# Attention masks formed by ScalarE as positive amounts that are subtracted, in a four-layer graph network kernel

**Profiler page.** One profiled execution on the slowest core, in us unless ns is written; L12 is line 12 of the kernel. 1 busy time (PEld: TensorE's weight loads), 2 busy tenths in 40 slices (PEclk: granted clock), 3 DMA queues, 4 the chain that ended last, 5 costly groups with the idle time before them and its releaser, 6 DMA issues.

```text
span 2172.4 us, 44933 instructions
## 1 busy us (share of the span) xinstructions
PE 1959.6 (90%) x14885; PEld 1792.2 (82%) x14885; DVE 1643.6 (76%) x5344; ACT 1543.3 (71%) x4018; POOL 1056.8 (49%) x1229
## 2 busy tenths in 40 slices
PE   4999899988999899998999889998999989999756
PEld 3899888978898888988889788988889888898533
DVE  7765878777787877778787777778777787877674
ACT  3776696866879577885868668695777868686363
POOL 2546644455445654456444654446544564455200
PEclk8999999999999999999999999999999999999766
DMA  3201010110001101010101100011110111001011
GB/s 113 93 21 30 6 45 21 58 35 24 26 21 64 30 32 35 26 59 13 45 21 53 40 25 26 21 61 33 32 35 26 40 30 45 21 37 34 21 40 39
DMA packets 69437, 79.98 MB, mean 37 GB/s; under 512 B 4348, under 2 KB 59716, under 8 KB 69188
## 3 DMA queue, kind: packets, MB, share of 16 engines
q1 hardware_dynamic: 68800, 76.58, 11.1%
q10 hardware_dynamic: 388, 0.29, 0.1%
HBM read 68.21 MB, written 8.65 MB: 35 GB/s over the span
## 4 chain that ended last, share of the span: by engine, by line
PE 42%; ACT 26%; DVE 17%; issue 7%; POOL 4%; DMA 1%; ACTq 0%; POOLq 0%; DVEq 0%
PE ps L1435 13%; ACT u L899 7%; PE ps L1454 7%; PE ps L1288 5%; PE ps L1416 3%; PE ps L1469 3%; ACT gf L929 3%; DVE u L1064 3%; ACT L929 3%; ACT z L905 3%; PE ps L1303 2%; PE ps L1375 2%; PE ps L1417 2%; POOL gl L774 2%; ACT gh L941 2%
## 5 line engine op out<-in xcount | busy, mean ns | idle before, releaser
L774 POOL TENSOR_TENSOR gl<-gf,gh 128x512 fp32r<-128x512 f32 x384 | 521.3, 1360 | 536.8 <-ACT gh L941 533.9
L929 ACT ACTIVATE gf<-ps,cols 128x256 f32<-128x256 f32 x768 | 311.8, 482 | 80.0 <-PE ps L1435 78.7
L1435 PE MATMUL ps<-hTh,W1h 128*128 128x256 f32 x1536 | 337.2, 302 | 16.8 <-issue 12.7
L1435 PE MATMUL ps<-hTh,W1l 128*128 128x256 f32 x1536 | 317.6, 289 | 0.0
L1435 PE MATMUL ps<-hTl,W1h 128*128 128x256 f32 x1536 | 317.3, 289 | 0.0
L1454 PE MATMUL ps<-W2h,gh 128*128 128x258 f32 x1536 | 271.8, 300 | 3.3 <-ACT gh L941 1.8
L1435 PEld LDWEIGHTS ps<-hTh,W1h 128*128 128x128 f32 x1536 | 245.2, 197 | 22.9 <-issue 17.3
L1469 PE MATMUL ps<-W2h,gl 128*128 128x258 f32 x1536 | 253.5, 296 | 4.6 <-POOL gl L774 4.6
L1454 PE MATMUL ps<-W2l,gh 128*128 128x258 f32 x1536 | 248.0, 284 | 0.0
L1435 PEld LDWEIGHTS ps<-hTh,W1l 128*128 128x128 f32 x1536 | 245.9, 196 | 0.0
L1435 PEld LDWEIGHTS ps<-hTl,W1h 128*128 128x128 f32 x1536 | 245.5, 196 | 0.2 <-POOL hTl L751 0.2
(11 more groups left out here) (225 smaller groups left out, 4309.9 us busy)
## 6 DMA issues: line engine op xcount, KB each, us to landing
u<-target_rows SPq DMA_DIRECT2D x60, 512.0 KB, 4.1
xc<-in_x_dram SPq DMA_DIRECT2D x64, 128.0 KB, 3.7
xt<-in_x_dram SPq DMA_DIRECT2D x16, 512.0 KB, 4.5
out_dram<-V SPq DMA_DIRECT2D x15, 512.0 KB, 3.2
u<-in_L_gnn_W_dram SPq DMA_DIRECT2D x12, 512.0 KB, 3.8
adjM<-in_adj_dram SPq DMA_DIRECT2D x32, 128.0 KB, 2.2
adjT<-in_adj_dram SPq DMA_DIRECT2D x15, 256.0 KB, 4.0
xc<-target_rows SPq DMA_DIRECT2D x4, 512.0 KB, 4.3
```

The costliest lines, as they stand in the source:

```text
L774: pool.tensor_tensor(gl[:, (FP * o + p) % NS, :], gf[:, (FP * o + p) % NG, :], gh[:, (FP * o + p) % NS, :].bitcast(F32), ALU.subtract).the ...
L929: i = act.activation(gf[:, (FP * o + p) % NG, c * CM:(c + 1) * CM], ps[:, FF1 + p % 2, c * CM:(c + 1) * CM], ACT.Gelu, bias=b1T[:, l, 2 * ...
L1435: ins = pe.matmul(ps[:, FF1 + p % 2, c % 2 * CM:(c % 2 + 1) * CM], w[:, l, k, c * P:(c + 1) * P], v[s % 2][:, k, :], start=(i == 0 and k = ...
```

**Timings so far.**

| What | Value |
|---|---|
| Time, median of 3 (range) | 2177.06 us (2172.4 to 2178.13) |
| Profiled execution, its own time | 2174.12 us |
| Its span in the profile | 2172.4 us |
| TensorE (PE) busy | 1959.6 us, 90% |
| VectorE (DVE) busy | 1643.6 us, 76% |
| ScalarE (ACT) busy | 1543.3 us, 71% |
| GpSimd (POOL) busy | 1056.8 us, 49% |
| Chain that ended last | PE 42%, ACT 26%, DVE 17%, issue 7%, POOL 4% |
| Mean granted TensorE clock | 0.954 |

**Task.**

```python
# layer 0, three rounds, with the diagonal always allowed
mask = adjacency_matrix.astype(jnp.float32) + jnp.eye(n, dtype=jnp.float32) > 0
scores = jnp.where(scores >= 0, scores, 0.2 * scores)
scores = jnp.where(mask, scores, -jnp.inf)
attn = jax.nn.softmax(scores, axis=-1)
...
# layer 1, one head          # layer 2, eight heads
e = jnp.where(adj == 0, MASK_VAL, e)
...
scores = jnp.where(mask, scores, NEG_INF)      # mask = (A > 0)
```

**Change tried.** ScalarE forms both masks in one activation, Relu(1e30 - 1e30 * adj), which is 1e30 or 0. The small mask still goes through GpSimd's product with the off-diagonal tile. TensorE multiplies the masks by a minus identity, and VectorE subtracts the large one. The small mask is at place 167 in ScalarE's order (GpSimd's product moves to 168), and the large one moves from place 0 to place 370 of the tail.

```diff
-M_LN0, M_LN0_RS, M_Z0, M_MASK = 44, 145, 252, 167
+M_LN0, M_LN0_RS, M_Z0, M_MASK, M_DIAG = 44, 145, 252, 167, 168
+G1_MASK = 370
...
+            pool.memset(amount[:, :], -MASKED).then_inc(i_pool.sem, 1)
+            pool.memset(minusb[:, :], 0.0).then_inc(i_pool.sem, 1)
...
-                pool.wait_ge(*adjM_loaded(c.n0, 1))
-                if c.post:
-                    pool.wait_ge(*s_filled(c.before, 1))
-                carry_waits()
-                pool.tensor_scalar(neg0[c.s][:, :, :], adjM[:, :, :], 0, MASKED, ALU.is_le,
-                                   ALU.mult).then_inc(neg_part.sem, 1)
                 pool.wait_ge(*neg_part(c.n0, 1))
...
-                if h == M_MASK and c.new:
+                if h == M_DIAG and c.new:
                     mask0(c)
...
-                if h == 0:
-
-                    pool.wait_ge(*w.adjT_loaded(q, 1))
-                    if not w.first(it, r):
-                        pool.wait_ge(*w.o_filled(Seg(it, 2, r - 1), 2))
-                    carry_waits()
-                    pool.tensor_scalar(w.neg1[:, :, :], w.adjT[:, :, :], 0, MASKED, ALU.is_le,
-                                       ALU.mult).then_inc(w.neg1_ready.sem, 1)
...
+                if h == M_MASK and c.new:
+
+                    act.wait_ge(*adjM_loaded(c.n0, 1))
+                    if first_segment(c):
+                        act.wait_ge(*i_ident(0, 3 + LX))
+                    if c.post:
+                        act.wait_ge(*s_filled(c.before, 1))
+                    act.activation(neg0[c.s][:, :, :], adjM[:, :, :], ACT.Relu, scale=MASKED,
+                                   bias=amount[:, 0:1]).then_inc(neg_part.sem, 1)
...
+                if h == G1_MASK:
+                    act.wait_ge(*w.adjT_loaded(q, 1))
+                    if w is work[0]:
+                        act.wait_ge(*i_ident(0, 3 + LX))
+                    if not w.first(it, s):
+                        act.wait_ge(*w.o_filled(Seg(it, 2, s - 1), 2))
+                    act.activation(w.neg1[:, :, :], w.adjT[:, :, :], ACT.Relu, scale=MASKED,
+                                   bias=amount[:, 0:1]).then_inc(w.neg1_ready.sem, 1)
...
-                                                     ALU.add, ALU.add)
+                                                     ALU.add, ALU.subtract)
...
-                pe.matmul(ps[:, bank, 0:n * P], identb[:, :], neg[:, :, :].rearrange("p g n -> p (g n)"),
+                pe.matmul(ps[:, bank, 0:n * P], minusb[:, :], neg[:, :, :].rearrange("p g n -> p (g n)"),
```

More of the change, by code:

```diff
@@ L154, in build @@
         identb = sb("identb", [P, P], BF16)
+        minusb = sb("minusb", [P, P], BF16)
+        amount = sb("amount", [P, 1])
         offdiag = sb("offdiag", [P, P], BF16)
@@ L698, in _ @@
             pool.memset(epsG[:, :], EPS).then_inc(i_pool.sem, 1)
-            pool.wait_ge(*i_pool(0, 5))
+            pool.memset(amount[:, :], -MASKED).then_inc(i_pool.sem, 1)
+            pool.memset(minusb[:, :], 0.0).then_inc(i_pool.sem, 1)
+            pool.wait_ge(*i_pool(0, 7))
             eyes = [resI[:, k, 2:P + 2] for k in range(LX)]
-            for t, fill in [(identb[:, :], 1.0), (offdiag[:, :], 0.0)] + [(e, 1.0) for e in eyes]:
+            for t, fill in [(identb[:, :], 1.0), (minusb[:, :], -1.0), (offdiag[:, :], 0.0)] + [(e, 1.0) for e in eyes]:
                 pool.affine_select(out=t, in_=t, compare_op=ALU.not_equal, fill=fill,
                                    base=0, pattern=[[-1, P]], channel_multiplier=1).then_inc(i_ident.sem, 1)
-            pool.wait_ge(*i_ident(0, 2 + LX))
+            pool.wait_ge(*i_ident(0, 3 + LX))
             def carry_waits():
@@ L1210, in init @@
                 if (o, h) == (-1, 312):
-                    dve.wait_ge(*i_ident(0, 2 + LX))
+                    dve.wait_ge(*i_ident(0, 3 + LX))
                     dve.wait_ge(*i_tabs(0, i_tabs.per))
@@ L1502, in init @@
                     pe.wait_ge(*i_w3(0, KC))
-            pe.wait_ge(*i_ident(0, 2 + LX))
+            pe.wait_ge(*i_ident(0, 3 + LX))
             pe.wait_ge(*i_colrows(0, i_colrows.per))
```

**Effect.** About level: a run takes 0.43% less time than it did.

The changed kernel takes 2168.88 us (median of 6 runs, 2164.64 to 2170.69) where the kernel before took 2177.10 us (2172.40 to 2180.93) beside it: 8.2 us less. The ratio is 0.9957, with a 95% interval of 0.9943 to 0.9972. The profiled execution itself took 2169.03 us, with a span of 2167.3 us against 2172.4 us before.

What follows compares the result with a forecast made beforehand. TensorE was busy for 90% of the span, and no single engine was said to wait for the masks. From 2177 us, 5 returned by VectorE and 1 charged for ScalarE gave 2173 us, range 2161 to 2184.

Steps and rivals of the forecast that it cites:

- the class that was given 0.33: The outcome of the changed kernel being faster by over 0.3%, given a chance of 0.33.
- GpSimd's share of the chain is not the masks: In the chain of waits, GpSimd's 4% was said to be the low feed-forward product and inverse roots, not masks.
- VectorE gets back 5 us: At VectorE's label comparisons beside the masks: 6 to 13 us could return if all on the path; 5 counted.
- ScalarE pays 25 us of work and 1 us of time: ScalarE's 32 small and 16 large masks: 15 + 10 = 25 us more busy time, charged as 1 us.
- Minus identity and the subtraction cost nothing: TensorE's multiplication by minus identity and VectorE's subtraction were said to cost what they did before.
- The feared way to the other side: Masks ahead of conversions in ScalarE's queue pass half of its 25 us to the low product and TensorE: about 2189 us.

**Why the time fell, and where the prediction went wrong.**

The main cause: two of the 48 masks, the first and the last large one, stood at a bad place in GpSimd's queue. There are eleven traces, one each of the kernel before, of the changed kernel and of nine variants. In them the stretch around the first large mask (from the 13th to the 14th product with a small mask) takes 2.9 us less on average whenever this mask is not at the head of its slot on GpSimd, and the stretch from the last product with a small mask to the end 5.2 us less whenever the last large mask isn't. Together that is 8.1 us. These two are also the only masks in the chain of waits of before, 2.96 and 1.93 us, and only behind them does TensorE wait for a low part (the rest that rounding leaves of the feed-forward activations), 2.88 and 1.76 us. With only these two masks moved to a later place, and both still formed by GpSimd, both waits are gone and the kernel took 2168.86 us, 0.9957 of before, the ratio of the whole change. At these two places the order decides, and not the engine that forms the mask.

That the two places make up the whole of the measured 8.2 us is not shown. In the traces of before and after alone they give 3.1 and 5.2 us, 3.3 us are lost elsewhere, 2.3 of them ahead of the first place, and the spans differ by 5.1 us. The kernel before with two idle memsets added, as many as the change has, took 2169.62 us, nearly the time of the change; but its trace gains 7.4 us in the long stretch between the two places (1677.38 us against 1684.77) and only 0.2 us at the first and none at the second, while the change has 1685.43 us there. So the two are different gains, though of one size.

How it works. GpSimd takes its queue in order, as the trace shows: the low part starts 0.08 us after the mask ahead of it ends. At the first mask TensorE had nothing else in its order and waited 2.88 us for that part. VectorE's statistics of the product with it began 2.4 us later than in the changed kernel, counted from the 13th product with a small mask, and VectorE's two normalisations soon after took 1.47 us instead of 0.72; that makes up the 3.1 us of this pair. TensorE's clock fell to 0.50 behind the wait, but little of the cost is the clock's: with two idle memsets the same wait of 2.88 us left the clock at 1.00, and the stretch still took 21.69 us against 21.93, as TensorE then waited 3.71 us for VectorE at its end instead of 1.20. With the two masks put back into the changed kernel the wait of 2.90 us came again, but the stretch took only 20.71 us: the two normalisations took 0.73 us there, against 1.46 to 1.71 us in the five kernels that form this mask at place 0 and the small masks on GpSimd too. In these five a low part of GpSimd ran beside them; no run isolates that as the cause.

At the last mask the chain itself runs through it, 1.93 us and its gaps, 2.25 us in all. On average 2.8 us more lie behind it in the serial tail: from the normalisation z to the end it is 136.0 us with the mask between the low parts and 133.2 without. They go with TensorE's clock: over the ten us from z the granted clock is 0.50 to 0.66 in the first group and 0.99 to 1.00 in the second, and the products of layer 2's projection there take 6.61 us before and 4.17 after. In the pair of before and after only 1.4 us lie behind z. Another 1.5 us lie ahead of the low parts, where two kernels with this mask moved are nearly as slow as before (69.8 and 69.6 us from the last product with a small mask, against 70.2 before and 68.7 after), so that they are not due to the mask.

In the steady part the masks stood in the same queue, but in the trace of before TensorE waits for no low part there, and the engine of the 37 masks in it is worth nothing that the traces show.

Point by point:

- **The forecast was 2173 us, 2161 to 2184, with "within 0.3%" the likeliest.** The time, 2168.88, lies in the range and on the forecast side; the gain of 8.2 us is twice the 4 that were summed, and at 0.43% it falls into the class that was given 0.33. That the number came out so near is luck: the gain came from a cause that the prediction had ruled out, and an idle memset alone moves the median as far.
- **"GpSimd's share of the chain is not the masks."** This step failed. It was read from the 4% of the chain's summary, which lists only the largest lines. The chain in order of time had the first and the last large mask in it, 2.96 and 1.93 us, and TensorE waited 2.88 and 1.76 us for the low parts behind them. So the large mask's move from place 0 to place 370, which the sum has at nothing, was what paid.
- **VectorE gets back 5 us, as less of GpSimd's work runs beside its label comparisons.** The relief is real as busy time: the label comparisons fell by 7.1 us, within the 6 to 13 that were estimated, and VectorE as a whole by 5.5. That it shortens the kernel is not borne out: the chain of waits holds 67.9 us of these comparisons before and 69.6 after, and the stretch that holds 37 of the masks takes 1683.67 us with some or all of them on ScalarE and 1684.20 with them on GpSimd. A gain of a few us is not excluded either, as single traces of this stretch differ by up to 10 us. With the first and the last large mask put back and the other 46 moved, the kernel took 2173.12 us against 2178.09, 5.0 less, which is within what an idle memset does. The Trainium skill says, on the page "SBUF — State Buffer", section "SBUF: two separate sides", that GpSimd shares a pair of ports with VectorE under an exclusive lock, and that whichever starts first, a GpSimd instruction or a VectorE one of certain kinds, holds the pair for the whole instruction. The fall of 7.1 us goes the same way; no run here isolates the lock.
- **ScalarE pays 25 us of work and 1 us of time.** The size was close: 495 ns for a small mask and 720 for a large one instead of the 482 and 632 borrowed from operations of the same width, 27.3 us in all, 23.8 in the busy sum. That it costs little was right: only 0.3 us shows, in the stretch behind the first large mask (from the 14th to the 16th product with a small mask), 49.4 to 49.5 us in each kernel with the small masks on ScalarE and 49.1 to 49.2 in the others.
- **Minus identity and the subtraction cost nothing.** Right: TensorE's product with the mask takes 283 ns at the median in both traces, and VectorE's operation with the large mask 342 and 341.
- **The feared way to the other side, masks that delay ScalarE's conversions and with them the low part, 2189 us,** did not come: in the trace after, TensorE waits for no low part.

**What to carry to other kernels.**

For an operation on an engine with slack, ask what stands behind it in the same queue and who waits for that, at each of its occurrences and above all at the first and the last, where other work may be missing that hides it; the chain in order of time shows what its summary by line leaves out. Moving the operation a few places later may give what moving it to another engine gives. For differences below half a per cent, time a change that does nothing beside the real one, and compare stretches between marks that both kernels share.

**What the runs showed of the hardware that was not expected.**

One idle memset at the start moved the kernel before from 2179.17 to 2171.54 us (two of them: from 2178.09 to 2169.62), and one moved the changed kernel to 2158.20 us, where it had taken 2168.88. In the traces part of this lies in the long middle stretch, 1677.3 to 1687.5 us for nearly the same work, and in where TensorE's clock falls: a wait of 2.9 us at the same place left a granted clock of 0.50 over the next four us in one kernel and 1.00 in another. The Trainium skill says, on the page "TensorE: Matmul & The Clock Gate", section "What's actually happening", that the number of matmuls at the lower clock differs between runs of one kernel; the runs here agree in kind, as the mean granted clock of the kernel before lies between 0.950 and 0.958 over 17 executions, with 2181.94 us at 0.950 and 2172.88 at 0.958. That the clock accounts for all of the scatter was not shown: the trace with one memset has the same middle stretch as before, 1684.31 us against 1684.77, and only one execution of each kernel has a trace. So the two places sum to 8.1 us on average, but pairs that differ from these two kernels by idle instructions alone have medians from 0.7 us apart (2169.62 before, 2168.88 after) to 20 us apart (2178.09 and 2158.20).
